# A three-stage convolution chain: row-wise fit sums, seam transfers on GpSimd, seam copies on VectorE

### What does this kernel compute?

```python
def conv_layer(x, w1, b1, w2, b2):             # layers 0, 1 and 3; 3x3, 16 -> 16 channels
    out = relu(conv2d_same(x, w1, b1))
    return conv2d_same(out, w2, b2) + x

def fit_layer(x):                              # layer 2
    x_left = pad(x[..., :W - 1], one zero column on the left)
    xc = x - x_left
    In_max = abs(xc).max()
    x1 = part_quant1(xc, In_max, 8)            # round to a power-of-two step
    d = x1 in 8x8 blocks, [0]                  # image 0 only: block, channel, 64 pixels
    a1, a2 = channels 0 and 1 of each block; a_base = [a1, a2, 1]
    flat = a1 and a2 both constant in the block
    ATA = a_base @ a_base.T                    # 3x3; the unit matrix where det == 0
    p = inv(ATA) @ a_base @ d                  # 3 coefficients for each block and channel
    r1 = part_quant1(a_base.T @ p, In_max, 8)
    loss_sum = ((d - r1) ** 2).sum(-1)
    rr = where((loss_sum <= 10) & ~flat, r1, d)
    return rr + x_left                         # rr is added to every image
```

### What does the change do?

Three edits in three stages.

- Fit: the sums on TensorE take a contiguous row of 2 x 256 elements per matmul, for both channels of the chunk, instead of every eighth element of all rows; VectorE then reduces eight adjacent sums. The loss sums use half as many matmuls of twice the width. The coefficient and selection arithmetic is regrouped into fewer and wider VectorE operations, and the geometry is scaled once.
- First stage: the input seam transfers move from SyncE's list to GpSimd's, behind the subtraction of the same step.
- Last stage: the even-seam copies move from GpSimd to VectorE, behind the hidden-layer seam copies; all output stores move to GpSimd, and SyncE only loads.

```diff
@@ first stage, SyncE
-                if at + 2 < n_units:
-                    input_seam(s + 2, at + 2, quot(2 + XR, XR))
                 if at + 3 < n_units:
                     load(s + 3, at + 3)
@@ first stage, GpSimd
+            def input_seam(n, at, rounds):
+                if at >= XR - 1:
+                    pool.wait_ge(conv_done[0], n - XR + 2)
+                    pool.sem_inc(pool_begun, 1)
+                pool.wait_ge(x_in[at % XR], 128 * rounds)
+                pool.sem_inc(pool_begun, 1)
+                for p in range(2):
+                    if at + p < n_units:
+                        for q in (32 * p, 64 + 32 * p):
+                            pool.dma_start(x_seam[q:q + 32, (at + p) % XR, :, MIDDLE],
+                                         x_rows[q:q + 32, at % XR, :, MIDDLE]).then_inc(x_seamed[(at + p) % XR], 16)
...
             def step(s, at, quot):
                 if at >= 4 and at - 4 < n_units:
                     difference(s - 4, at - 4, lambda d: quot(d - 4, XR))
+                if at + 2 < n_units:
+                    input_seam(s + 2, at + 2, quot(2 + XR, XR))
@@ fit, TensorE
-        sums = [ctx.enter_context(nc.psum_tensor(f"sum{k}", [128, BLK, CB], F32)) for k in range(4)]
+        sums = [ctx.enter_context(nc.psum_tensor(f"sum{k}", [128, CC, WH], F32)) for k in range(4)]
...
-            def columns(out, t, unit):
-                cells = t.rearrange("p rc (b k) -> p (rc b) k", k=BLK)
-                for k in range(BLK):
-                    last = pe.matmul(out.rearrange("p r n -> p (r n)"), unit, cells[:, :, k],
-                                     start=k == 0, stop=k == BLK - 1)
+            def add_rows(out, t, rows, unit):
+                for r in rows:
+                    last = pe.matmul(out[:, :, :], unit, t[:, CC * r:CC * (r + 1), :],
+                                     start=r == 0, stop=r == BLK - 1)
                 return last
...
-                columns(sums[3][:, ROW_HALVES[half], :], miss[:, HALVES[half], :], ident[:, :]).then_inc(loss_summed, 1)
+                add_rows(sums[3], miss, ROW_HALVES[half], ident[:, :]).then_inc(loss_summed, 1)
@@ fit, VectorE: coefficients
-                for a, s_ in enumerate((given[0], given[1])):
-                    tt(tmp, g3, over_c(s_), ALU.mult)
-                    then(v.scalar_tensor_tensor(cen[:, a, :, :], tmp, -1.0 / NPX,
-                                                mom[:, a, :, :], ALU.mult, ALU.add))
-                for a, own in enumerate((given[4], given[2])):
-                    tt(coef[:, a, :, :], cen[:, a, :, :], over_c(own), ALU.mult)
-                    tt(tmp, cen[:, 1 - a, :, :], over_c(given[3]), ALU.mult)
-                    tt(coef[:, a, :, :], coef[:, a, :, :], tmp, ALU.subtract)
-                    tt(coef[:, a, :, :], coef[:, a, :, :], over_c(given[5]), ALU.mult)
...
+                tt(tmp, mom[:, 2:3, :, :].broadcast_to([128, 2, CC, NB]), both(0), ALU.mult)
+                tt(cen[:, :, :, :], mom[:, 0:2, :, :], tmp, ALU.subtract)
+                v.tensor_tensor(coef[:, 0:2, :, :], cen[:, :, :, :], both(2), ALU.mult).then_inc(chain, 1)
+                for a in range(2):
+                    v.tensor_tensor(tmp[:, a, :, :], cen[:, 1 - a, :, :], over_c(geo_p[:, 4:5, :]), ALU.mult) \
+                        .then_inc(chain, 1)
...
+                tt(coef[:, 0:2, :, :], coef[:, 0:2, :, :], tmp, ALU.subtract)
+                tt(tmp, coef[:, 0:2, :, :], both(0), ALU.mult)
+                then(v.scalar_tensor_tensor(coef[:, 2, :, :], g3, 1.0 / NPX, tmp[:, 0, :, :], ALU.mult, ALU.subtract))
+                tt(coef[:, 2, :, :], coef[:, 2, :, :], tmp[:, 1, :, :], ALU.subtract)
...
-                for a in range(3):
-                    then(v.copy_predicated(coef[:, a, :, :], keep.bitcast(I32), mom[:, a, :, :]))
+                then(v.copy_predicated(coef[:, :, :, :], keep.bitcast(I32), mom[:, :, :, :]))
@@ fit, VectorE: select
-                ts(loss, loss, LOSS_TH, ALU.is_le)
-                ts(loss, loss, -1.0, ALU.mult, 1.0, ALU.add)
-                tt(loss, loss, over_c(flat[:, :, :]), ALU.max)
+                then(v.scalar_tensor_tensor(loss, loss, LOSS_TH, over_c(flat[:, :, :]), ALU.is_le, ALU.is_le))
@@ last stage, SyncE
-                if at >= 3 and at - 3 < n_units:
-                    store(sp, 0, s - 3, at - 3)
                 if at + 4 < n_units:
                     load(s + 4, at + 4)
@@ last stage, GpSimd
-                if at + 2 < n_units:
-                    even_seam(s + 2, at + 2)
                 if at >= 3 and at - 3 < n_units:
-                    store(pool, 1, s - 3, at - 3)
+                    for u in range(2):
+                        store(pool, u, s - 3, at - 3)
@@ last stage, VectorE
+            def even_seam(n, at):
+                dve.wait_ge(x_ready, n + 1)
+                if at >= 1:
+                    dve.wait_ge(x_seam_odd, n)
+                if at >= XR:
+                    dve.wait_ge(conv_done[0], n - XR + 1)
+                for q in (0, 64):
+                    v.tensor_copy(x_seam[q:q + 32, at % XR, :, MIDDLE], x_rows[q:q + 32, at % LR, :, MIDDLE]) \
+                        .then_inc(x_seamed, 1)
...
                         v.tensor_copy(h_seam[q:q + 32, at % XR, :, MIDDLE], h_rows[q:q + 32, at % XR, :, MIDDLE]) \
                             .then_inc(h_seamed, 1)
+                if at + 2 < n_units:
+                    even_seam(s + 2, at + 2)
```

More of the change, by code:

```diff
@@ L120, in build_phase_a @@
         pool_begun = sem("pool_begun")
-        seam_begun = sem("seam_begun")
         load_begun = sem("load_begun")
@@ L178, in store_difference, with step @@
                     sp.dma_start(dd[bass.ds(n, 1), :, :], dw[0:QUAD, at % XR, 0, :]).then_inc(d_stored[at % XR], 16)
[L180 to L193, removed]
             for n in range(3):
                 load(n, n)
-            for n in range(2):
-                input_seam(n, n, 1)
-            def step(s, at, quot):
+            def step(s, at, _):
                 if at >= 5 and at - 5 < n_units:
@@ L239, in difference @@
                                    ALU.subtract).then_inc(d_ready, 1)
+            def input_seam(n, at, rounds):
[9 more added lines that the diff above has]
+                                         x_rows[q:q + 32, at % XR, :, MIDDLE]).then_inc(x_seamed[(at + p) % XR], 16)
+            for q in (32, 96):
+                pool.dma_start(x_seam[q:q + 32, 0, :, MIDDLE], zeros[q:q + 32, :, :]).then_inc(x_seamed[0], 16)
+            for n in range(2):
+                input_seam(n, n, 1)
             def step(s, at, quot):
@@ L446, in build_phase_q @@
         block = ctx.enter_context(nc.Block())
-        coef_p, tmp, keep, loss = work[:, 0:3, :, :], work[:, 3, :, :], work[:, 4, :, :], work[:, 5, :, :]
+        coef_p, tmp, loss = work[:, 0:3, :, :], work[:, 3:5, :, :], work[:, 5, :, :]
         lsb, inv, magic, magic_lsb = q[:, 1:2], q[:, 2:3], q[:, 4:5], q[:, 5:6]
@@ L563, in _ @@
             pe.wait_ge(ready, N_READY)
-            def columns(out, t, unit):
-                cells = t.rearrange("p rc (b k) -> p (rc b) k", k=BLK)
-                for k in range(BLK):
-                    last = pe.matmul(out.rearrange("p r n -> p (r n)"), unit, cells[:, :, k],
-                                     start=k == 0, stop=k == BLK - 1)
+            def add_rows(out, t, rows, unit):
+                for r in rows:
+                    last = pe.matmul(out[:, :, :], unit, t[:, CC * r:CC * (r + 1), :],
+                                     start=r == 0, stop=r == BLK - 1)
                 return last
-            ROW_HALVES = (slice(0, BLK // 2), slice(BLK // 2, BLK))
+            ROW_HALVES = (range(BLK // 2), range(BLK // 2, BLK))
             def moments(n):
@@ L577, in moments @@
                     pe.wait_ge(mom_ready, 3 * n)
-                columns(sums[2][:, :, :], d[:, n % 3, :, :], ident_r[:, :]).then_inc(summed, 1)
+                add_rows(sums[2], d[:, n % 3, :, :], range(BLK), ident_r[:, :]).then_inc(summed, 1)
                 for a in range(2):
                     pe.wait_ge(prod_ready[a], n + 1)
-                    columns(sums[a][:, :, :], prod[a][:, :, :], ident[:, :]).then_inc(summed, 1)
+                    add_rows(sums[a], prod[a], range(BLK), ident[:, :]).then_inc(summed, 1)
             def sum_loss(n, half):
@@ L668, in flatness @@
                 tt(flat[:, :, :], sm(0), sm(1), ALU.mult)
-            s1, s2, c11, c12, c22, inv_det, singular = (geo[:, k:k + 1, :] for k in range(7))
+            m1, m2, c22, c11, c12, singular = (geo[:, k:k + 1, :] for k in range(6))
+            s1, s2 = mom[:, 2, 0:1, :], mom[:, 2, 1:2, :]
             def geometry():
                 s11, s12, s22 = mom[:, 0, 0:1, :], mom[:, 0, 1:2, :], mom[:, 1, 1:2, :]
-                then(v.tensor_copy(geo[:, 0:2, :], mom[:, 2, 0:2, :]))
+                ts(geo[:, 0:2, :], mom[:, 2, 0:2, :], 1.0 / NPX, ALU.mult)
                 tt(sm(1), s11, s22, ALU.mult)
```

(52 more changed lines are left out.)

### What did one profiled run look like?

The page is one execution under the profiler, slowest core; times in us unless marked ns, Lnnn a source line. Parts: engine busy times, 40 slices in busy tenths (PEclk is TensorE's granted clock), DMA queues, the critical chain, the costliest instruction groups (busy, mean ns, idle before and its releaser), DMA issues. The chain is left out here.

```text
span 4718.9 us, 183561 instructions
## 1 busy us (share of the span) xinstructions
PE 4455.3 (94%) x74592; PEld 1769.3 (37%) x74592; DVE 3477.9 (74%) x3850; ACT 2343.6 (50%) x2130; POOL 1830.5 (39%) x1837
## 2 busy tenths in 40 slices
PE   7999999999999999999999987995999999999998
PEld 2333333333333344444444422232433333333333
DVE  4777777777767777777777766775888887888886
ACT  3444444444445444554555433432555555555554
POOL 1111111111111111111111112332888888888887
PEclk9999999999999999999999998997999999999999
DMA  4555555555555555555555542423778777777776
GB/s 115 158 157 156 155 157 158 158 158 158 156 153 153 147 148 150 150 149 148 148 148 148 147 133 54 97 64 95 227 240 241 242 239 244 235 237 240 238 240 188
DMA packets 489386, 793.38 MB, mean 168 GB/s; under 512 B 103088, under 2 KB 135856, under 8 KB 489264
## 3 DMA queue, kind: packets, MB, share of 16 engines
q1 hardware_dynamic: 456496, 724.46, 53.6%
q0 software_dynamic: 32768, 67.17, 4.9%
HBM read 352.92 MB, written 301.99 MB: 139 GB/s over the span
## 5 line engine op out<-in xcount | busy, mean ns | idle before, releaser
L85 PE MATMUL ps<-h_rows,weights 64*32 64x512 f32 x12288 | 1450.4, 590 | 8.9 <-DVE h_seam L344 8.9
L85 PE MATMUL ps<-h_seam,weights 64*32 64x512 f32 x12288 | 1434.8, 590 | 0.0
L238 POOL TENSOR_TENSOR dw<-ow 128x1024 f32<-128x1024 f32 x256 | 484.8, 1894 | 2328.9 <-DVE ow L361 2328.9
L344 DVE COPY h_seam<-h_rows 32x1024 f32<-32x1024 f32 x1032 | 705.0, 683 | 740.1 <-ACT h_rows L308 723.9
L308 ACT ACTIVATE h_rows<-ps,bias_t 128x1024 f32<-128x1024 f32 x508 | 566.0, 1114 | 926.2 <-PE ps L85 921.2
L85 PEld LDWEIGHTS ps<-h_rows,weights 64*32 64x32 f32 x12288 | 551.5, 106 | 767.4 <-issue 767.2
L85 PE MATMUL ps<-x_seam,weights 64*32 64x512 f32 x6192 | 734.4, 595 | 98.1 <-DMA x_seam<-x_rows 85.8
L885 POOL COPY x_seam_b<-x_rows_b 32x1024 f32<-32x1024 f32 x516 | 681.8, 1321 | 213.6 <-DVE x_rows_b L983 194.8
L85 PE MATMUL ps_b<-h_rows_b,weights 64*32 64x512 f32 x6144 | 718.1, 590 | 43.3 <-DVE h_seam_b L997 40.9
L85 PE MATMUL ps_b<-x_seam_b,weights 64*32 64x512 f32 x6192 | 727.2, 591 | 29.5 <-POOL x_seam_b L885 29.5
L85 PE MATMUL ps<-x_rows,weights 64*32 64x512 f32 x6192 | 732.7, 596 | 0.0
(11 more groups left out here) (109 smaller groups left out, 5340.9 us busy)
## 6 DMA issues: line engine op xcount, KB each, us to landing
x_seam<-x_rows SPq DMA_DIRECT2D x1030, 128.0 KB, 2.5
x_rows<-x_in SPq DMA_DIRECT2D x2048, 64.0 KB, 2.3
layer_rows<-ow SPq DMA_DIRECT2D x256, 512.0 KB, 3.3
left<-layer_rows SPq DMA_DIRECT2D x256, 512.0 KB, 4.3
fit<-layer_rows SPq DMA_DIRECT2D x512, 128.0 KB, 4.0
out<-ow_b SPq DMA_DIRECT2D x1024, 64.0 KB, 2.4
out<-ow_b POOLq DMA_DIRECT2D x1024, 64.0 KB, 2.1
layer_differences<-dw SPq DMA_DIRECT2D x128, 128.0 KB, 2.9
```

The lines of the kernel that those rows point to most:

```text
L85: last = pe.matmul(ps[32 * c:32 * c + 32, a, :], weights[64 * a:64 * a + 64, k, p, kw, :], src[64 * a:64 * a + 64, e, OFF - 1 + kw:OFF - 1 ...
L238: pool.tensor_tensor(dw[:, slot, :, :], ow[:, slot, :, MIDDLE], ow[:, slot, :, OFF - 1:OFF + W - 1], ALU.subtract).then_inc(d_ready, 1)
L344: v.tensor_copy(seam[q:q + 32, slot, :, MIDDLE], rows[q:q + 32, r, :, MIDDLE]).then_inc(done, 1)
```

### What were the times without the change?

| what | value |
|---|---|
| time, median of 3 runs | 4719.66 us (4719.4 to 4722.96) |
| profiled execution, time and span | 4720.6 us, 4718.9 us |
| whole span: TensorE, VectorE, ScalarE, GpSimd busy | 4455.3, 3477.9, 2343.6, 1830.5 us |
| first stage, 200 to 2700 us (2500 us): TensorE, VectorE, GpSimd busy | 2438.25 (44591 matmuls), 1809.76, 438.69 us |
| fit stage, 3100 to 3150 us (50 us): TensorE, VectorE, GpSimd busy | 50.00 (76 matmuls), 39.32, 20.44 us |
| last stage, 3400 to 4600 us (1200 us): TensorE, VectorE, GpSimd busy | 1163.35 (21072 matmuls), 979.35, 1019.06 us |
| granted TensorE clock, as a share of full speed, in these three stretches | 1.00, 1.00, 1.00 |
| granted clock from 2850 to 2900 us, TensorE busy 33.88 of 50 us | 0.81 |

### What happened to the run time?

Faster: a run takes 5.5% less time than it did.

The changed kernel takes 4461.4 us (median; 4459.72 to 4461.63) against 4721.15 us of the kernel before on the same chip: ratio 0.945, 95% interval 0.943 to 0.947, 260 us less. The forecast was 4517 us, 4470 to 4590: the direction was right, the gain was larger than the range allowed for.

A forecast was written before the change was run, and what follows sets the result against it. SyncE's queue was taken to bound the first stage, TensorE the fit, and VectorE's late hidden seams to delay TensorE in the last; about 65, 105 and 35 us sum to 205 us less, predicting 4517 us, 4470 to 4590.

The forecast's parts named there:

- the fit's term: Fit: contiguous sums make VectorE the limit at 35 to 36 us a chunk; eight chunks save about 95 us, start and drain 10.
- The wait in the first stage: First stage: seams on SyncE's queue leave TensorE idle 62 of 2500 us; moving them to GpSimd takes off about 65 us.
- The last stage's term: Last stage: TensorE waits 34.8 of 1200 us for hidden seams behind late tiles, as SyncE also stores; 35 us less expected.
- The rival by which the kernel would have become slower: Last stage: copies stay at 1.01 us, VectorE needs 6.55 us a unit, stage grows about 280 us; slower 0.06.
- Doubts about the clock and GpSimd: Fit: a falling granted clock, 0.81, may take some gain back; first stage: GpSimd, busy 439 of 2500 us, has room for four issues.

### Why the prediction had the direction right and the gain too small

The main cause of the 260 us is the length of SyncE's list of transfers, which was as long as the step in both convolution stages. In the first stage, taking the seams off it gave 112 of the 260 us; in the last stage, taking the stores off it, together with the copies' move, gave 62. The fit's contiguous sums and regrouped operations gave 86. The forecast had 65, 35 and 105 us for the three. So the step that failed is the sizing of TensorE's waits in the convolution stages from its idle time, short by 47 and 27 us; the fit's term, 19 us too large, hid a part of that. (The forecast's own sum, 4719.7 less 205, is 4515 us and not 4517.)

**The wait in the first stage was sized from busy time, and that was too small.** The prediction took TensorE's idle time, 62 of 2500 us, as all that the seams cost, and expected 65 us. The mechanism was right: SyncE's queue issued eight loads (5.9 us), a store (0.65 us) and, once the loads had landed, four seams (2.6 us), one behind the other, and that filled a step of 10.8 us in the mean. In the first half of the stage the list also holds a store of the differences (0.55 us): there the queue never waited for a landing, and the step was 10.88 us; in the second half, without that store, it waited 62 of 1150 us, and the step was 10.63. Moving the seams alone took 120 us off (ratio 0.974, 0.973 to 0.976), and moving half of the loads instead, with the seams left where they were, 114 us. The size failed, since a convolution matmul is recorded as 0.59 us long while the next eight follow after 0.43 us. TensorE in the kernel before, at the end of a step (start, us):

```profile
2111.81 0.59 PE L85 MATMUL ps<-h_rows,weights 64*32 64x512 f32 x1
...
2112.24 0.59 PE L85 MATMUL ps<-h_rows,weights 64*32 64x512 f32 x1
...
2112.32 0.59 PE L85 MATMUL ps<-h_seam,weights 64*32 64x512 f32 x1
2112.90 0.59 PE L85 MATMUL ps<-x_seam,weights 64*32 64x512 f32 x1
```

From 2111.81 to 2112.24 is one group, 0.43 us. The next group, the first of the new step, reads the seam and starts 0.66 us later, at 2112.90. That is 0.23 us of waiting, and the profile shows no idle time at all, since the last matmul of the group before seems to run until 2112.91. Over the records from 200 to 2600 us this step from the last group to the first took 0.88 us in the mean against 0.43 for every other, so 0.455 us a step were lost; times 258 steps that is 117 us, where 112 were gained. The count of matmuls in equal stretches says the same. The kernel before, 200 to 2600 us:

```profile
200.00:2600.00 2400.00, 2339.26 (x42775) 956.20 (x42757) 1735.98 (x2008) 1183.56 (x1117) 421.64 (x223) 1.00 0.54 153
```

The changed kernel issued 44638 matmuls in the same 2400 us, 4.4% more, though TensorE was "busy" for 97.5% of the stretch before (2339 of 2400). The Trainium skill, Perfetto Trace Analysis, warns in its opening note that matmul busy time is a bad measure of how close a kernel is to its limit, because matmuls are pipelined, and in its section on the Tensor Engine instruction that the recorded end is estimated; this trace agrees that they are pipelined, 0.59 us recorded against 0.43 us of spacing.

**The last stage's term failed in the same way.** The prediction put 35 us on TensorE's wait for the hidden seams, from 34.8 us of idle time in 1200. From the last group of the first convolution to the first group of the second the records show 0.73 us in the mean against 0.43, so 0.30 us a unit and 77 us over 256 units; the changed kernel has 0.48 us there, which leaves 13. The difference, 64 us, is about what the stage gained (62). The cause that was named held: tiles came late because SyncE both loaded and stored. SyncE's queue in the last stage before, over one unit:

```profile
3600.14 2.94 SPq L841 DMA_DIRECT2D out<-ow_b  x4
3603.34 0.62 SPq L853 DMA_DIRECT2D left<-layer_rows  x1
3604.15 1.17 SPq L855 DMA_DIRECT2D fit<-layer_rows  x2
3605.58 2.94 SPq L841 DMA_DIRECT2D out<-ow_b  x4
```

Four stores and three loads begin anew after 5.44 us, which is the whole unit (1200/220 = 5.45 us); the queue waited for anything else during 5.2 of 1200 us. In the changed kernel, without the stores, it waited for 596 of 1000. With the copies moved and SyncE's list as it was, nothing was gained (ratio 1.001), and with two loads per unit taken from SyncE and the copies left on GpSimd 49 us were (0.985 to 0.991). The copies' move then makes room for the rest. VectorE's copies fall from 1.01 to 0.69 us, and GpSimd could hardly have taken all stores beside its own copies: two copies at 1.32 us and eight stores at 0.60 us would be 7.4 us a unit, an estimate from the two profiles; no run moved the stores alone.

**The rival by which the kernel would have become slower did not come.** It held that VectorE's copies stay at 1.01 us when it has four of them. They took 0.68 to 0.69 us, as they did with the copies' move alone, and 1.11 us in the run that left GpSimd's copies in place. So the stretch was due to those copies, and GpSimd's stores do not cause it: the four copies, the addition (1.22 us) and the final sum (1.28 us) make 5.2 us a unit, under TensorE's pace, as forecast.

**In the fit the pace was right but for a collision that was left out.** The contiguous product sums run at 0.45 us for 512 columns instead of 0.93, as the prediction took from the convolutions' matmuls (0.44), and VectorE became the limit; the loss sums stayed at 0.67 us, behind VectorE's work. VectorE was to need 35 to 36 us a chunk; it took 38.6. VectorE over time in the changed kernel:

```profile
2872.03 7.97 DVE L652 TENSOR_TENSOR prod<-d,base 128x4096 f32<-128x4096 f32 x1
...
2879.91 1.27 DVE L757 TENSOR_TENSOR fit_q<-base,work 128x512 f32<-128x512 f32 x2
```

GpSimd in the same stretch:

```profile
2871.21 4.50 POOL L482 TENSOR_TENSOR miss<-d,fit_q 128x2048 f32<-128x2048 f32 x1 [11.11 <-ACT fit_q L524]
2880.07 8.95 POOL L470 TENSOR_TENSOR prod<-d,base 128x4096 f32<-128x4096 f32 x1 [4.36 <-DVE prod L652]
```

The product started 0.8 us after GpSimd's subtraction and ended 4.29 us after the end of it, about its own 4.43 us: it got hardly anything done before. At the old pace, 47.6 us a chunk, the subtraction was over before the product began. With that subtraction cut to an eighth the product took 4.42 us again, the chunk 35.0 us, and the fit 23 us less, of which about 5 are the shorter subtraction's own at the end of the fit. The collision stretched the last five of the eight products by 3.54 us each, 18 us, which is nearly all of the 19 that the fit fell short of its 105. The Trainium skill, SBUF — State Buffer, section "Who interferes with whom", says that a VectorE instruction with two SBUF inputs contends with a GpSimd instruction that reads SBUF, and that with at most one SBUF input, outside the two-port modes, it doesn't. This trace agrees: the product reads two SBUF tiles and took 7.97 us, while the fit's multiplications, which read one tile in SBUF and one in PSUM, kept 0.68 to 0.69 us throughout.

**Doubts about the clock and GpSimd were not borne out.** From 2800 to 3050 us the granted clock in the fit fell to between 0.76 and 0.86, but TensorE was busy for 27 to 36 of each 50 us there and VectorE for 47 to 49. GpSimd's issues cost 0.63 us for a seam and 0.60 us for a store, within its spare time.

### What carries over to other kernels?

Size a wait of TensorE from the spacing of matmul starts, across the wait and away from it, or from the count of matmuls in equal stretches, not from idle time: here the idle time showed about half of it. When one queue issues loads, stores and what depends on the loads, add up its whole list against the step, with the gaps between the issues (four stores that last 0.59 us each took 2.94 us). Where the list was as long as the step, moving the seams or half of the loads off it was worth the same here (120 and 114 us). When a stage gets faster, look at which VectorE and GpSimd instructions on SBUF will newly overlap, and charge the overlap to one of them.

### What did the runs show of the hardware that was not expected?

In these runs a VectorE instruction held up by GpSimd waited nearly to the end of GpSimd's instruction, however small it was. With the sums contiguous but the small operations as before, a TENSOR_SCALAR of 64 elements, from SBUF to SBUF, took 2.92 us instead of 0.195, and ended 0.05 us after a 4.50 us subtraction on GpSimd; the operations of the same size just before it, with an operand in PSUM, ran beside the same subtraction in 0.22 us. So which instruction pays depends on where the overlap falls: this one at a chunk of 40.9 us, the product (3.5 us more) at 38.6.

It also depends on which of the two begins first. In the third chunk of the changed kernel VectorE's product began 0.04 us ahead of the subtraction, and GpSimd paid: the product kept its 4.42 us, and the subtraction took 8.76 us instead of 4.50. VectorE, then GpSimd:

```profile
2796.31 4.42 DVE L652 TENSOR_TENSOR prod<-d,base 128x4096 f32<-128x4096 f32 x1
```

```profile
2796.35 8.76 POOL L482 TENSOR_TENSOR miss<-d,fit_q 128x2048 f32<-128x2048 f32 x1 [6.13 <-ACT fit_q L524]
```
